# Setup of the weights made part of the piece schedule of the first batch

### What does this kernel compute?

```python
mod = (silu(c) @ wmod).reshape(8, 6, 1, 256)       # sa, ca, ga, sb, cb, gb
ga, gb = (2 * (g >= 0) - 1) * maximum(abs(g), 0.25)
h = layernorm(x) * (1 + ca) + sa
q, k, v = per-head 16x16 products of h; rope on q and k
x = x + ga * softmax(causal(q @ k.T / 16)) @ v     # one head of 256
h = layernorm(x) * (1 + cb) + sb
for l in range(2):
    q, k, v = split(shift_token(h) @ wqkv[l])      # 8 heads of 64, l2norm, xpos rotary
    h = h + local_attention(q, k, v) @ wo[l]       # windows of 128, each sees the one before
    a, g = split((layernorm(shift_token(h)) * ln_g[l] + ln_b[l]) @ w1[l] + b1[l])
    h = h + (a * gelu(g)) @ w2[l] + b2[l]
x = x + gb * h
```

### What was edited?

The setup block is gone. Its steps become pieces of the main block (names with z, and bw, c., d. for the ln_b product and the hi and lo parts of each weight), each placed once by a begin time in the table `ONCE`. The table `EDGE` gives the pieces of the first batch begin times of their own up to about 198 on the plan's scale; later pieces keep `BEGIN`. Weights are staged one layer at a time in mlp and rows, and waits at the first user of each weight take the place of the end of the block. The modulation columns are computed on TensorE directly in their layout (zM) and no longer read back from DRAM, the small attention weights are spread by a matmul (zR) and a mask instead of 24 loads and 12 selects on GpSimd, and w1 is scaled by ln_g within the hi and lo steps. The whole-tile fills of ht fall away.

```diff
-        u_tail = sb("u_tail", [P, 512], F16)
...
-        XN = sb("XN", [P, 2, 2, DIM])
-        XS = sb("XS", [P, NT, P])
-        ot = [sb(f"ot_{s}", [P, 4, P], F16) for s in ("hi", "lo")]
+        rows = sb("rows", [P, 11 * 256])
+        XN = rows[:, 0:1024].rearrange("p (r t n) -> p r t n", r=2, t=2)
+        XS = rows[:, 1024:2048].rearrange("p (t n) -> p t n", t=NT)
+        ot = [rows[:, 2048 + 256 * s:2304 + 256 * s].bitcast(F16).rearrange("p (h n) -> p h n", h=4) for s in range(2)]
+        u_tail = rows[:, 2560:2816].bitcast(F16)
...
+        st_qkv = mlp[:, 0:3072].rearrange("p (c n) -> p c n", c=NC)
+        st_w2 = mlp[:, 3072:4352].rearrange("p (j n) -> p j n", j=NJ)
+        st_w2t = mlp[:, 4352:4608]
+        st_w1 = rows[:, 0:4 * HID].rearrange("p (c n) -> p c n", c=NC)
+        st_wo = [xu[:, 1, 0:4, :], ar_b[:, 4160:5184].rearrange("p (c n) -> p c n", c=4)]
+        mrow = xu[0:BATCH, 1, 4:8, :].rearrange("p t d -> p (t d)")
+        mtmp = yt[0:BATCH].rearrange("p r d -> p (r d)")
+        w_mod = ar_b[:, 0:3072].rearrange("p (c n) -> p c n", c=NC)
+        w_col = ar_b[:, 3072:4096].rearrange("p (c k n) -> p c k n", c=NC, k=2 * NC)
+        bd_f = ar_a[:, 0:768].rearrange("p (c s n) -> p c s n", c=NC, s=3)
+        w_rep = ar_a[0:AD, 768:1536].rearrange("p (s n) -> p s n", s=3)
+        c_row = ar_a[0:BATCH, 1536:1792]
+        c_e, silu = (ar_a[:, 1792 + 16 * i:1808 + 16 * i].rearrange("p (c n) -> p c n", c=NC) for i in range(2))
+        spread = ar_a[:, 1824:1952]
+        blocks = ar_a[:, 1952:1960]
+        lgb = sb("lgb", [P, 2, DEPTH, NC])
+        qks = raw1[:, 0:512].rearrange("p (l k d) -> p l k d", l=DEPTH, k=4)
+        m_f = raw1[:, 512:768]
+
...
-        setup(nc, ctx, locals())
...
+            if k == "zT":
+                return s_modc, 1
+            if k == "zR":
+                return s_bdf, 1
+            if k == "zW":
+                return s_mre, 1
+            if k == "bw":
+                return s_bias, at("zf", *ids)
...
+                    elif k == "zc":
+                        sp.dma_start(c_row, cond).then_inc(l_c, 16)
+                        for c in range(NC):
+                            sp.dma_start(w_mod[:, c, :], wmod[c * P:(c + 1) * P, :]).then_inc(l_mod, 16)
+                    elif k == "zm":
+                        sp.wait_ge(s_mrow, 4)
+                        sp.dma_start(mod_rows, mrow).then_inc(l_store, 16)
+                    elif k == "zq":
+                        l = piece[1]
+                        if l:
+                            for c in range(NC):
+                                sp.wait_ge(s_dq, at("dq", l - 1, c))
+                        sp.dma_start(st_qkv, wqkv[l].rearrange("(c p) n -> p c n", p=P)).then_inc(l_qkv, 16)
+                    elif k == "zw":
+                        l = piece[1]
+                        if l:
+                            for i in range(2):
+                                sp.wait_ge(s_dw, at("dw", l - 1, i))
+                            for h in range(4):
+                                sp.wait_ge(s_bw, at("bw", l - 1, h))
+                        sp.dma_start(st_w1, w1[l].rearrange("(c p) n -> p c n", p=P)).then_inc(l_w1, 16)
+                    elif k == "zv":
...
+                        if b == 0 and t == 0:
+                            pe.wait_ge(s_bdl, 1)
...
+                        if L < DEPTH and w < 2:
+                            for c in range(NC):
+                                pe.wait_ge(s_dq, at("dq", L, c))
...
+                    elif k == "zM":
+                        pe.wait_ge(s_silu, 1)
+                        pe.wait_ge(s_colA, 1)
+                        pe.wait_ge(s_colD, 1)
+                        bk = bank["zT",]
+                        for i in range(2 * NC):
+                            for c in range(NC):
+                                last = pe.matmul(ps[:, bk, (2 + i) * BATCH:(3 + i) * BATCH], w_col[:, c, i, :],
+                                                 silu[:, c, :], start=(c == 0), stop=(c == 1), skip_group_check=True)
+                        last.then_inc(s_mT, 1)
+                    elif k == "zW":
+                        bk = claim(pe, "zW")
+                        for i in range(2):
+                            for c in range(NC):
+                                last = pe.matmul(ps[0:BATCH, bk + i, :], silu[:, c, :],
+                                                 w_mod[:, c, (1 + i) * 512:(2 + i) * 512], start=(c == 0), stop=(c == 1))
+                        last.then_inc(s_mr, 1)
+                    elif k == "bw":
+                        l, h = ids
+                        pe.wait_ge(l_w1, 16 * (l + 1))
+                        pe.wait_ge(l_lg, 64)
+                        if h == 0:
+                            claim(pe, "bw", l)
+                        bk = bank["bw", l]
+                        for j in range(3 * h, 3 * h + 3):
+                            if j < 2 * NJ:
+                                a, r, m = (HID, 0)[j % 2] + (j // 2) * P, 0, P
+                            else:
+                                a, r, m = ((HID, 0)[j - 2 * NJ] + NJ * P, (0, GT)[j - 2 * NJ], TAIL)
+                            o = min(j, 2 * NJ)
+                            for c in range(NC):
+                                last = pe.matmul(ps[r:r + m, bk, o:o + 1], st_w1[:, c, a:a + m], lgb[:, 1, l, c:c + 1],
+                                                 start=(c == 0), stop=(c == 1), skip_group_check=True)
+                        last.then_inc(s_bw, 1)
...
+                        if s < 2 and n == 0:
+                            act.wait_ge(s_do, at("do", 1))
+                        if s < 2 and n == 1:
+                            act.wait_ge(s_masks, 1)
+                            act.wait_ge(s_xp, 2)
...
+                    elif k == "za":
+                        for i, q in enumerate((w_q, w_k, w_v)):
+                            act.dma_start(w_rep[:, i, :], q.rearrange("q d h -> q (d h)")).then_inc(l_wr, 16)
+                        for i, (lo, hi) in enumerate(((0, 2), (2, NT))):
+                            act.dma_start(cos_t[:, lo:hi], rope_cos[:, lo:hi]).then_inc(l_tab[i], 16)
+                            act.dma_start(sin_t[:, lo:hi], rope_sin[:, lo:hi]).then_inc(l_tab[i], 16)
+                    elif k == "ze":
+                        act.wait_ge(s_cT, 1)
+                        act.activation(c_e, ps[:, bank["zT",], 0:2 * BATCH].rearrange("p (c n) -> p c n", c=NC), ACT.Exp,
+                                       scale=-1.0).then_inc(s_ce, 1)
+                    elif k == "zd":
+                        act.wait_ge(l_mod, 32)
+                        act.activation(w_col[:, 0].rearrange("p (k c) (h q) -> p k (c h) q", k=2, q=AD),
+                                       w_mod[:, 0, 0:512].rearrange("p (k q h) -> p k h q", k=2, h=AH),
...
+                    elif k == "cq":
+                        l, c = ids
+                        act.wait_ge(l_qkv, 16 * (l + 1))
+                        act.activation(wqkv_p[0][:, l, c, :], st_qkv[:, c, :], ACT.Copy).then_inc(s_cq, 1)
...
+                    elif k == "cw":
+                        l, i = ids
+                        act.wait_ge(l_w1, 16 * (l + 1))
+                        act.wait_ge(l_lg, 64)
+                        act.wait_ge(s_fill, 1)
+                        for c, (dst, src) in itertools.product(range(NC), w1_blocks(w1_p[0][:, l], st_w1, i)):
+                            last = act.activation(dst[:, c], src[:, c], ACT.Copy, scale=lgb[:, 0, l, c:c + 1])
+                        last.then_inc(s_cw, 1)
...
+                    elif k == "zn":
+                        dve.wait_ge(s_mT, 1)
+                        src = ps[:, bank["zT",], 2 * BATCH:6 * BATCH].rearrange("p (k b) -> p b k", b=BATCH)
+                        dve.tensor_copy(modc_all[:, :, 0:NC], src[:, :, 0:NC])
+                        dve.tensor_scalar(modc_all[:, :, NC:2 * NC], src[:, :, NC:2 * NC], 1.0, None,
+                                          ALU.add).then_inc(s_modc, 1)
...
+                    elif k == "dq":
+                        l, c = ids
+                        dve.wait_ge(s_cq, at("cq", l, c))
+                        dve.tensor_tensor(wqkv_p[1][:, l, c, :], st_qkv[:, c, :], wqkv_p[0][:, l, c, :],
+                                          ALU.subtract).then_inc(s_dq, 1)
...
+                    elif k == "dw":
+                        l, i = ids
+                        dve.wait_ge(s_cw, at("cw", l, i))
+                        for c, ((dst, src), (hi, _)) in itertools.product(
+                                range(NC), zip(w1_blocks(w1_p[1][:, l], st_w1, i), w1_blocks(w1_p[0][:, l], st_w1, i))):
+                            last = dve.scalar_tensor_tensor(out=dst[:, c], in0=src[:, c], scalar=lgb[:, 0, l, c:c + 1],
+                                                            in1=hi[:, c], op0=ALU.mult, op1=ALU.subtract)
+                        last.then_inc(s_dw, 1)
```

(101 more changed lines are left out.)

464 lines of the change are left out of this document (210 added, 254 removed), and 135 rows, old and new, of the table EDGE.

### What does the profiler show before the change?

How to read it: one execution, slowest core, us unless ns; L and a number is a source line. 1 busy time by engine, 2 the same in 40 slices (tenths; PEclk the granted TensorE clock), 3 DMA queues, 4 the chain that set the end, 5 groups by cost and what they waited for, 6 DMA issues and landing times.

```text
span 2805.9 us, 70201 instructions
## 1 busy us (share of the span) xinstructions
PE 2601.4 (93%) x25068; PEld 1761.0 (63%) x25068; DVE 2358.9 (84%) x7199; ACT 1727.6 (62%) x4165; POOL 1316.3 (47%) x965
## 2 busy tenths in 40 slices
PE   2399998999999999999989999899999999999997
PEld 2166665666666665666666666566665666666665
DVE  3489898988879887898988989889887988889895
ACT  2147774577646776377754777457764677637784
POOL 1146443555436553455534644345543555335552
PEclk9799999999999999999999999999999999999999
DMA  5100001000000000000000000100000000000000
GB/s 168 37 1 6 8 9 36 4 7 7 20 23 5 8 6 22 20 6 7 6 26 16 6 9 9 36 3 6 7 20 23 5 8 5 22 20 6 7 5 20
DMA packets 58024, 46.75 MB, mean 17 GB/s; under 512 B 18466, under 2 KB 54988, under 8 KB 57556
## 3 DMA queue, kind: packets, MB, share of 16 engines
q1 hardware_dynamic: 53520, 35.14, 4.5%
q10 hardware_dynamic: 4164, 7.12, 0.8%
HBM read 25.42 MB, written 8.44 MB: 12 GB/s over the span
## 4 chain that ended last, share of the span: by engine, by line
PE 65%; DVE 15%; issue 5%; ACT 4%; POOL 4%; DMA 2%; DVEq 0%; POOLq 0%; ACTq 0%
PE ps L137 13%; PE ps L139 12%; PE ps L138 12%; PE ps L450 6%; PE ps L434 4%; PE ps L343 4%; PE ps L417 4%; PE ps L394 3%; DMA XS<-xu 2%; PE ps L302 2%; PE ps L362 2%; DVE ar_b L806 2%; DVE small L763 1%; DVE ar_b L822 1%; POOL small L939 1%
## 5 line engine op out<-in xcount | busy, mean ns | idle before, releaser
L594 ACT ACTIVATE ar_b<-ar_b,small 128x192 f32<-128x192 f32 (+1 forms) x1024 | 446.2, 438 | 107.3 <-DVE small L806 104.6
L939 POOL TENSOR_TENSOR small<-small,neg_half 128x16 f32<-128x16 f32 x128 | 385.5, 3012 | 182.3 <-DVE small L768 177.9
L943 POOL TENSOR_TENSOR ar_c<-ar_c 128x1024 f32<-128x1024 f32 x128 | 309.4, 2417 | 224.7 <-DVE ar_c L794 222.4
L806 DVE CUSTOM_DVE_ANT_0 ar_b<-ps,mask_t,small 128x192 f32<-128x192 f32 x896 | 321.7, 412 | 14.6 <-PE ps L417 12.6
L250 POOL TENSOR_SCALAR stats<-stats 128x2 f32<-128x2 f32 x128 | 36.1, 282 | 597.3 <-DVE stats L854 255.8
L137 PE MATMUL ps<-wqkv_hi,ht_hi 128*128 128x512 f16 x768 | 292.4, 381 | 0.0
L139 PE MATMUL ps<-wqkv_hi,ht_lo 128*128 128x512 f16 x768 | 291.1, 379 | 0.0
L138 PE MATMUL ps<-wqkv_lo,ht_hi 128*128 128x512 f16 x768 | 291.1, 379 | 0.0
L137 PE MATMUL ps<-ht_hi,w_hi 128*128 128x512 f16 (+1 forms) x704 | 272.3, 387 | 11.3 <-DVE ht_lo L758 11.3
L822 DVE TENSOR_SCALAR ar_b<-ar_b,rsw 128x192 f32<-128x192 f32 (+1 forms) x1024 | 273.1, 330 | 9.0
L139 PE MATMUL ps<-ht_hi,w_lo 128*128 128x512 f16 (+1 forms) x704 | 271.5, 386 | 0.0
(11 more groups left out here) (177 smaller groups left out, 6557.9 us busy)
## 6 DMA issues: line engine op xcount, KB each, us to landing
xu<-in_L_attn_x_dram SPq DMA_DIRECT2D x32, 256.0 KB, 2.9
out_dram<-xu SPq DMA_DIRECT2D x64, 128.0 KB, 2.7
XS<-xu SPq DMA_DIRECT2D x128, 63.5 KB
ar_a<-in_L_ffn_wqkv_dram ACTq DMA_DIRECT2D x1, 3072.0 KB, 17.0
modb<-mod_rows SPq DMA_DIRECT2D x8, 384.0 KB, 5.8
XS<-xu SPq DMA_DIRECT2D x112, 0.5 KB
ar_a<-in_L_wmod_dram SPq DMA_DIRECT2D x1, 1536.0 KB, 7.7
xu<-in_L_ffn_w_dram SPq DMA_DIRECT2D x1, 1364.0 KB, 9.3
```

The source lines that it names most:

```text
L594: last = act.activation(pw, pw, ACT.Exp, bias=mnw[:, n % 2, h:h + 1], scale=-1.0, accum_out=smw[:, n % 2, h:h + 1])
L806: last = dve.tensor_tensor_reduce(out=PW[:, pw_at(f, q, i) + c:pw_at(f, q, i) + KW], in0=ps[:, bk, i * KW + c:(i + 1) * KW], in1=mask, sca ...
L939: pool.tensor_tensor(rinv[:, n % 4, :], ssm[:, n % 2, :], neg_half[:, 0:16], ALU.pow).then_inc(s_rinv, 1)
L943: pool.tensor_tensor(M1[:, n % 2, :], M1[:, n % 2, :], M2, ALU.add).then_inc(s_add, 1)
```

### How long did it take before?

| what | value |
|---|---|
| time before, median of 3 runs | 2806.47 us (2806.05 to 2808.83) |
| profiled execution, its own time | 2807.64 us |
| its span | 2805.9 us |
| granted TensorE clock, mean | 0.984 of full speed |
| PE (matmul) busy | 2601.4 us, 93% of the span |
| DVE (VectorE) busy | 2358.9 us, 84% |
| ACT (ScalarE) busy | 1727.6 us, 62% |
| POOL (GpSimd) busy | 1316.3 us, 47% |
| data moved in the first 20 us | 341 GB/s |
| first load of x issued | 108.97 us |
| PE busy in each 327 us from 440 to 2729 us | 314.38 to 317.56 us |

### What was predicted before the run?

TensorE was taken to set the pace in the main block, behind 116.50 us of setup. The sum was 2806.5 - 97 (earlier start) + 11 (displaced work) + 14 (new waits) = 2734.5 us; predicted 2735 us, range 2712 to 2758 us.

### Faster or slower?

The kernel now needs 2.5% less time.

The changed kernel takes 2738.88 us, the median of 4 runs (2734.67 to 2740.08); beside it the kernel before took 2806.26 us. The ratio is 0.9754, with a 95% interval of 0.9741 to 0.9767: 67.4 us less. The forecast was 2735 us.

A forecast was written before the change was run, and what follows sets the result against it.

The forecast's parts named there:

- The start: First projection matmul: near 22 us instead of 119.03, 97 us sooner, from 9 us loads, 2 landing, 5 columns, 3 to 6 chain.
- TensorE's displaced work: ln_b products and modulation-row matmuls, some 23 us, fall behind the projection's start; about 11 us come back as lost time.
- New waits: TensorE behind the new start: about half of VectorE's 26 us of splits and scalings, 14 us, come as new waits.
- The forecast's check by TensorE's idle time: Whole kernel: work near 2599 us, idle near 105 us after 160 us and 19 + 14 us in the first stretch; 2737 us.
- splits and scalings: VectorE behind the new start: some 26 us of these, fitting in amount beside 191.3 of 223.5 us busy, not in place.
- The later batches: Batches after the first: they keep their table and their time.

### Why was the prediction right, and which of its steps were not?

The direction and the size were right: 2735 us forecast, 2738.9 us measured. So was the mechanism: TensorE sets the pace once the first projection has started, and an earlier start takes its time off the whole. That the total is so close is partly luck, as two terms missed in opposite directions. The main cause of the outcome is the first batch's start: the first projection matmul came at 21.32 us instead of 119.03 us, and 30.1 of those 97.7 us were given back.

**Where the 67 us came from.** Two sources, and the forecast named only the second. The new setup is shorter by itself: run ahead of the first batch, on the old table, it brought the projection to 72.4 us, and the kernel took 2765.7 us, 42.8 us less than before. The trace of the kernel before shows where its setup stood. TensorE's ln_b products waited until 46.78 us for the scales; wmod was fetched at 43.2 us, when a tile came free; and the modulation columns were written to DRAM and read back by 32 small loads whose issue took 15.1 us, so that x was requested at 108.97 us. Ahead of the first batch, but in its new form, the setup requests x at 48.79 us. How the 43 us divide among these steps, and what the common end of the old setup block on all engines cost, no run tested. The other 25 us came from running setup and first batch into each other, and most of it only with the order made for it: with the setup inside the first batch the old order took 2760.1 us, with the setup ahead the new order took 2765.7 us, both together 2738.9 us.

**The start.** The forecast was a projection near 22 us, from 3 MB of loads at 341 GB/s, the columns and the chain of layer norm. It came at 21.32 us, and its terms held too: 9 + 2 us were forecast for the loads and their landing, and wmod had landed at 11.06 us; the columns were in place at 16.1 us, and the split of the first normalized rows was done at 20.2 us. The last 1.1 us TensorE was still at the modulation rows.

**TensorE's displaced work.** The forecast put 23 us of ln_b products and modulation rows behind the start, took 12 us as absorbed by old idle time, and wrote 11 us. That term was mis-sized: the added work was 9.5 us, not 23. The modulation rows, 5.66 us, ran before the projection, and the 96 ln_b products took 10.1 us, not 18: 12 of them took 1.47 us at a granted clock of 1.00, where the kernel before needed 9.06 us for 48, and the kernel with the setup ahead 9.09 us for 48 at a granted clock of 0.50.

**New waits.** The forecast gave 14 us of new TensorE waits and let the displaced work fill 12 us of old idle time, 2 us more idle time on balance; it was 20.6 us more. This is the step that was most off, 18.6 us too low, and the 13.5 us by which the added work was too high nearly cancelled it: 30.1 us given back in all, where 11 + 14 = 25 were forecast. The forecast's check by TensorE's idle time came out for the same reason: 19 + 14 us in the new first stretch and 105 us behind it are 138 us, for 139.9 us measured, of which only 7.3 us lie ahead of the projection and 132.6 us behind it. From 24 to 80 us alone TensorE idled 21.3 us. VectorE's 24.7 us of splits and scalings match the 26 forecast, and it was busy 49.3 of these 56 us. The forecast held the amount to fit; it did not ask when the inputs land.

From 36 to 40 us nearly everything stood, VectorE for the scales until 39.9 us and ScalarE for wo until 41.3 us. The two stops lie side by side ahead of the first softmax exponent, which TensorE waits for and which started at 42.63 us. With VectorE's step moved behind the landing it started at 42.77 us and the kernel took 2742.8 us; with ScalarE's pieces moved, 43.75 us and 2739.2 us; with both moved, 34.91 us and 2737.8 us. So both landings hold the stretch up to there, and freeing it gained 1 us by the medians, within the noise. In that kernel VectorE next stood 4.1 us for the modulation rows, and TensorE worked only 3.10 us from 50 to 60 us.

Nor does the amount of VectorE's work hold it alone: with 13.7 us of that work left out the kernel took 2733.3 us, 4 to 6 us less and near the noise. Behind the landings TensorE waits longest for exponents that follow VectorE's reductions. How much the work and the order of this chain cost there was not separated.

**Why the order matters.** With the setup inside and the old order, the same matmuls behind the projection kept TensorE busy 15.7 us longer than in the change: the granted clock was 0.59, 0.67, 0.50 and 0.79 in the windows from 24 to 100 us, for 0.80, 0.73, 0.91 and 1.00 in the change. The rest of the 20.5 us between the two kernels' spans is the later projection (25.5 us for 21.3 us) and 0.6 us of idle time.

**The later batches.** The forecast said that they keep their time. The order of their pieces is the same, yet part of the gain went there. The load of the modulation rows of batch 1 is issued 74.3 us sooner than before (354.56 for 428.90 us), and the end is 67.6 us sooner. From that load to the end, a row of the kernel before and one of after:

```profile
428.90:2805.90 2377.00, 2276.75 (x21994) 1538.85 (x21991) 2046.05 (x6283) 1508.41 (x3642) 1151.15 (x834) 0.99 0.04 13
```

```profile
354.56:2738.30 2383.74, 2277.35 (x21994) 1538.34 (x21991) 2046.29 (x6283) 1509.30 (x3642) 1150.57 (x834) 0.99 0.04 13
```

The same 21994 matmuls are busy for the same time, but TensorE is idle 106.4 us instead of 100.3. Of these 6 us the list of its waits (us in total, times, longest) has a new entry:

```profile
PE ps L158 <- issue: 4.6, 3, 1.5
```

Three pauses in front of a projection or wqkv matmul for which the profile shows no cause. Every kernel built on the changed source has one to three of them, about 1.5 us each, and the kernel before none. They do not need the new order of the first batch: with the setup ahead, on the old table, there are two, 3.1 us of the 4.6 us by which TensorE was idle longer behind the projection than before. What they are stays open. No run tested whether the banks of the results, which the plan assigns anew for the later batches, have a part in it.

### What carries over to other kernels?

When a setup block stands ahead of a stretch that is bound by one engine, ask first how short the block can be by itself; here that was 43 of 67 us, and it needs no new order. Moving it into the work behind paid 6 us with the old order and some 25 us with one made for the mixture, and the sum has to include when each load lands on each in-order list, since work taken away ahead of a landing buys nothing. If two lists stop for two landings at once, moving one stop shows no gain, and moving both can run into a third. The start time of the first step that needs both lists shows this more plainly than the kernel's time does.

### What did the runs show of the hardware?

TensorE's clock in the first stretch depends on what it did just before. In the kernel before it had idled almost 30 us ahead of the transposes, and the projection matmuls of 384 columns took 0.50 us, at starts 0.32 us apart; the granted clock from 116.5 to 130 us was 0.64. In the change it had worked on setup matmuls from 12.2 us on without a break worth the name, and the same matmul took 0.34 us, at starts 0.16 to 0.17 us apart. These are the two levels, 1.2 and 2.4 GHz. The matmuls of the modulation rows show the step between them: the loads of their weights start 0.82 to 0.86 us apart up to 19.94 us and 0.43 us apart behind it. The Trainium skill, TensorE: Matmul & The Clock Gate, Part 1, says that "the default state is throttled, and activity releases the throttle"; the trace agrees. With the setup ahead of the first batch TensorE had stood 5.05 and 2.92 us just before the projection, and its first matmul took 0.50 us again, at a granted clock of 0.50. So setup matmuls placed right ahead of the projection made it cheaper: its first 12 matmuls start within 1.80 us in the change and within 3.50 us in the kernel before. One caution for readers of such rows: the change shows a granted clock of 1.00 from 0 to 24 us, across the step at 19.94 us, and the kernel before shows a granted clock of 1.00 from 40 to 60 us, while its 48 ln_b products took 9.06 us, the time that the same 48 took at a granted clock of 0.50 when the new setup ran ahead. So the 1.00 does not fit the durations in either place; why the record shows it stays open.

Loads can land late while the DMA engines are mostly idle. The last of the 16 and 32 KB loads of the scales, issued up to 26.5 us, and the 512 KB load of wo, issued at 26.57 us, landed at 39.9 and 41.3 us, while the first 256 KB of x, issued at 0.72 us, had landed by 3.8 us. The DMA engines were not full meanwhile, as this row of the change shows (DMA share and GB/s at its end; in the first 24 us they were 0.95 and 323 GB/s):

```profile
26.00:38.00 12.00, 8.69 (x54) 6.89 (x54) 8.57 (x27) 6.08 (x11) 3.80 (x3) 0.82 0.27 67
```

What held these loads stays open.

Filling 13,824 half-precision elements a partition with zeros took GpSimd 12.2 us, 0.9 ns an element of each partition. While it ran, VectorE's steps took longer: a copy of 512 single-precision elements a partition 4.66 us, for 0.61 us in the change.
